# Expert weights of the first token chunk: the second matrix in column slices, the first matrix in two buffers

## What was changed

Only chunk 0 is changed (`pp`). Its second-product weights go into 16 small tiles `w2f[o][j]`: for each of the 8 output slices of 128 columns there are two tiles of 1024 weight rows. Each is one DMA with rows of 128 float32 values, where `w2b`'s DMAs have rows of 512 values. A slice is refilled once its own matmuls of the half before are done. The first-product weights alternate between `w1b` and a new `w1b2`, which lies where `w2b` lies in chunk 1; the load for the next half is issued behind the current half's slices and waits for the first product of the half before. All of these DMAs are on GpSimd, through `E`, and count on one semaphore, `w1l`. Chunk 1 is as before.

```diff
--- before.py
+++ after.py
@@ -143,7 +143,14 @@
     sp_bf = place("sp_bf", [128, T], BF16, B_OFF + 24576)
 
     w1b = place("w1b", [128, NCH, 2048], BF16, A_OFF)
+    w1b2 = place("w1b2", [128, NCH, 2048], BF16, A_OFF + 32768)
     w2b = place("w2b", [128, 16, D], BF16, A_OFF + 32768)
+    W2F_OFF = [(B_OFF + 51200, B_OFF + 53248), (B_OFF + 55296, B_OFF + 59392),
+               (B_OFF + 61440, B_OFF + 63488), (B_OFF + 18432, B_OFF + 26624),
+               (S_OFF + 1024, S_OFF + 5120), (S_OFF + 9216, S_OFF + 13312),
+               (S_OFF + 17408, S_OFF + 21504), (S_OFF + 25600, S_OFF + 29696)]
+    w2f = [[place(f"w2f{s}_{j}", [128, 8, 128], BF16, W2F_OFF[s][j])
+            for j in range(2)] for s in range(8)]
 
     Qh = [place(f"Qh{h}", [65, T], BF16, A_OFF + h * 4096) for h in range(2)]
     Kh = [place(f"Kh{h}", [65, T], BF16, A_OFF + 8192 + h * 4096) for h in range(2)]
@@ -450,11 +457,21 @@
           out=xB[:, :, nts[0] * TS:(nts[-1] + 1) * TS],
           in_=xA[:, :, nts[0] * TS:(nts[-1] + 1) * TS], s="zin")
 
-    def w1_load(e, half, w=()):
+    def w1_load(e, half, buf=None, w=()):
+        if buf is None:
+            buf = w1b
         for dk in range(NCH):
-            E("gpsimd", "dma_start", out=w1b[:, dk, :],
+            E("gpsimd", "dma_start", out=buf[:, dk, :],
               in_=w1_d[e, dk * 128:(dk + 1) * 128, half * 2048:(half + 1) * 2048],
               w=(w if dk == 0 else ()), s="w1l", n=16)
+
+    def w2f_load(e, half, o, w=()):
+        for j in range(2):
+            r0 = half * 2048 + j * 1024
+            E("gpsimd", "dma_start", out=w2f[o][j],
+              in_=w2_d[e, r0:r0 + 1024, o * 128:(o + 1) * 128]
+              .rearrange("(hk p) o -> p hk o", p=128),
+              w=(w if j == 0 else ()), s="w1l", n=16)
 
     def w2_load(e, half, w=()):
         for oc in range(2):
@@ -471,11 +488,31 @@
 
     def moe(ch, hook=None):
         nts = CH_NTS[ch]
-        w1_load(HALVES[0][0], HALVES[0][1], w=(("zin", V("zin")),))
+        pp = (ch == 0)
+        w1done = {}
+        w2done = {}
+        mm2_0 = V("mm2")
+        w1_load(HALVES[0][0], HALVES[0][1], w1b, w=(("zin", V("zin")),))
+        w1done[0] = V("w1l")
         for hi, (e, half) in enumerate(HALVES):
-            w1_tgt = V("w1l")
-            ye_at_start = V("ye")
-            w2_load(e, half, w=(("ye", ye_at_start),))
+            if pp:
+                for o in range(NCH):
+                    if hi == 0:
+                        wo = (("zin", V("zin")),)
+                    else:
+                        wo = (("mm2", mm2_0 + NCH * (hi - 1) + o + 1),)
+                    w2f_load(e, half, o, w=wo)
+                    w2done[(hi, o)] = V("w1l")
+                if hi + 1 < len(HALVES):
+                    e2, h2 = HALVES[hi + 1]
+                    wn = (("zin", V("zin")),) if hi == 0 else \
+                        (("mm1", V("mm1")),)
+                    w1_load(e2, h2, (w1b, w1b2)[(hi + 1) % 2], w=wn)
+                    w1done[hi + 1] = V("w1l")
+            else:
+                ye_at_start = V("ye")
+                w2_load(e, half, w=(("ye", ye_at_start),))
+            w1_tgt = w1done[hi] if pp else V("w1l")
             if half == 0:
                 cl = nts[0] * TS
                 cw = len(nts) * TS
@@ -495,12 +532,13 @@
                 E("scalar", "activation", g_sb, bank(gq), AF.Copy,
                   w=(("gbc", V("gbc")), ("ye", V("ye"))), s="gsc")
                 gsb_tgt = V("gsc")
+                w1u = (w1b, w1b2)[hi % 2] if pp else w1b
                 for hk in range(16):
                     b = hk % 2
                     for dk in range(NCH):
                         hsem = "hes" if hk % 2 == 0 else "hev"
                         E("tensor", "matmul", bank(b),
-                          w1b[:, dk, hk * 128:(hk + 1) * 128],
+                          w1u[:, dk, hk * 128:(hk + 1) * 128],
                           xS[:, dk, lo:lo + TS], start=(dk == 0),
                           stop=(dk == NCH - 1),
                           w=((("w1l", w1_tgt), (hsem, V(hsem)))
@@ -522,10 +560,14 @@
                 he_tgt = (("hes", V("hes")), ("hev", V("hev")))
                 for o in range(NCH):
                     b = 2 + o % 2
-                    w2s = ("w2a", V("w2a")) if o < 4 else ("w2b", V("w2b"))
+                    if pp:
+                        w2s = ("w1l", w2done[(hi, o)])
+                    else:
+                        w2s = ("w2a", V("w2a")) if o < 4 else ("w2b", V("w2b"))
                     for hk in range(16):
-                        E("tensor", "matmul", bank(b),
-                          w2b[:, hk, o * 128:(o + 1) * 128],
+                        wt = (w2f[o][hk // 8][:, hk % 8, :] if pp
+                              else w2b[:, hk, o * 128:(o + 1) * 128])
+                        E("tensor", "matmul", bank(b), wt,
                           hbuf[:, hk, :], start=(hk == 0), stop=(hk == 15),
                           w=(((w2s, ("ye", max(0, V("ye") - 1)))
                               + he_tgt) if hk == 0 else ()),
@@ -538,9 +580,9 @@
                       xB[:, o, lo:lo + TS], ytmp, s="ye")
                     if hook is not None:
                         hook()
-            if hi + 1 < len(HALVES):
+            if not pp and hi + 1 < len(HALVES):
                 e2, h2 = HALVES[hi + 1]
-                w1_load(e2, h2, w=(("mm1", V("mm1")),))
+                w1_load(e2, h2, w1b, w=(("mm1", V("mm1")),))
 
     if stage < 4:
         scan_pump(T - TS)
```

## The program it belongs to

```python
# x_flat: tokens x 1024; w1: (8, 1024, 4096); w2: (8, 4096, 1024); gate: two largest of 8
h = relu(einsum('nd,edh->neh', x_flat, w1) + b1)
y = einsum('neh,eho->neo', h, w2) + b2
out_flat = einsum('ne,neo->no', dense_gate, y)
```

## Baseline

| | |
|---|---|
| time, three runs | 8732.95, 8985.25, 8952.82 us (median 8952.82) |
| the profiled execution's own time | 8710.6 us |
| span in the profile, slowest core | 8709.0 us |
| TensorE (PE) busy | 5784.1 us, 66% |
| GpSimd (POOL) busy | 407.3 us, 5% |
| traffic of the DMA queue that GpSimd fills | 284.33 MB, 21.8% of 16 engines' span |
| window 501 to 2345 us (chunk 0 of the experts): PE busy, granted clock | 1234.62 us, 0.89 |

### Its profile

One profiled execution on the slowest core, in us unless ns is written; L12 is line 12 of the kernel. 1 busy time (PEld: TensorE's weight loads), 2 busy tenths in 40 slices (PEclk: granted clock), 3 DMA queues, 4 the chain that ended last, 5 costly groups with the idle time before them and its releaser, 6 DMA issues.

```text
span 8709.0 us, 83494 instructions; the slowest of 8 cores (8678.5 to 8709.0 us)
## 1 busy us (share of the span) xinstructions
PE 5784.1 (66%) x24427; PEld 2319.4 (27%) x24427; DVE 2788.2 (32%) x4299; ACT 1542.2 (18%) x3342; POOL 407.3 (5%) x612
## 2 busy tenths in 40 slices
PE   2256766666648888888888888844556455645545
PEld 1122222222133333333333333311112111211111
DVE  0011111111232222222222222245554555455555
ACT  2312222222200100000000100112212221221111
POOL 0000000000000000000000000000000000000000
PEclk6579999999859999999999999975556555655677
DMA  1034444544322222233332222200000000000012
GB/s 44 0 55 77 76 77 75 78 76 76 64 38 40 39 39 39 39 47 48 49 47 44 39 39 39 39 9 7 10 10 5 6 10 10 5 5 5 0 17 51
DMA packets 237365, 321.72 MB, mean 37 GB/s; under 512 B 66198, under 2 KB 197782, under 8 KB 234902
## 3 DMA queue, kind: packets, MB, share of 16 engines
q0 software_dynamic: 226560, 284.33, 21.8%
q1 hardware_dynamic: 10390, 32.04, 1.2%
HBM read 583.71 MB, written 8.39 MB: 68 GB/s over the span
## 4 chain that ended last, share of the span: by engine, by line
PE 42%; DMA 25%; DVE 15%; issue 10%; ACT 7%; DVEq 1%; ACTq 0%; SPq 0%; POOLq 0%; PEldq 0%
PE psA L987 34%; DMA w1b<-w 16%; PE psB L987 8%; DMA w2b<-w 8%; DVE mcols L987 4%; ACT tanh_bf L987 4%; ACT PT L987 2%; DVE xA L987 2%; DVE Qpair L987 1%; DVE qraw L987 1%; DVE mtmp L987 1%; DVE rowT L987 1%; DVE mcol L987 1%; ACT rowT L987 1%; DVE xB L987 1%
## 5 line engine op out<-in xcount | busy, mean ns | idle before, releaser
L987 PE MATMUL psA<-xS,w1b 128*128 128x512 bf16 x8192 | 2055.9, 388 | 614.0 <-DMA w1b<-w 595.7
L987 PE MATMUL psA<-hbuf,w2b 128*128 128x512 bf16 x8192 | 1808.0, 383 | 126.0 <-DVE hbuf L987 70.5
L987 DVE TENSOR_SCALAR hbuf<-psA,b1c 128x512 bf16<-128x512 f32 x512 | 384.5, 751 | 2591.5 <-PE psA L987 2591.5
L987 PEld LDWEIGHTS psA<-xS,w1b 128*128 128x128 bf16 x8192 | 758.0, 99 | 1394.9 <-issue 674.1
L987 PEld LDWEIGHTS psA<-hbuf,w2b 128*128 128x128 bf16 x8192 | 795.8, 98 | 1114.5 <-issue 190.5
L987 ACT ACTIVATE tanh_bf<-psB,c_n 128x1 bf16<-128x1 f32 x2047 | 538.8, 263 | 1428.6 <-PE psB L987 1428.6
L987 PE MATMUL psB<-tanh_bf,AT_s 128*128 128x1 bf16 x2047 | 336.7, 164 | 494.1 <-ACT tanh_bf L987 454.0
L987 ACT ACTIVATE hbuf<-psA,b1c 128x512 bf16<-128x512 f32 x512 | 351.9, 687 | 1282.1 <-PE psA L987 1266.5
L987 ACT ACTIVATE PT<-psA 128x512 bf16<-128x512 f32 (+3 forms) x448 | 308.6, 689 | 1024.0 <-PE psA L987 1012.2
L987 PEld LDWEIGHTS psB<-tanh_bf,AT_s 128*128 128x128 bf16 x2047 | 201.7, 99 | 1051.2 <-issue 1039.9
L987 DVE SCALAR_TENSOR_TENSOR ytmp<-psA,b2c,g_sb 128x512 f32<-128x512 f32 x256 | 192.2, 751 | 601.4 <-PE psA L987 601.4
(11 more groups left out here) (152 smaller groups left out, 3577.4 us busy)
## 6 DMA issues: line engine op xcount, KB each, us to landing
w1b<-w POOLq DMA_DIRECT2D x256, 512.0 KB, 5.3
w2b<-w POOLq DMA_DIRECT2D x256, 512.0 KB, 5.4
xA<-xT SPq DMA_DIRECT2D x8, 1024.0 KB, 17.9
out<-ost SPq DMA_DIRECT2D x8, 1024.0 KB, 11.3
xA<-xT SPq DMA_DIRECT2D x8, 768.0 KB, 13.6
Qh<-Qpair SPq DMA_DIRECT2D x16, 256.0 KB, 3.4
Kh<-Qpair SPq DMA_DIRECT2D x16, 256.0 KB, 3.4
wqb<-WqT POOLq DMA_DIRECT2D x16, 128.0 KB, 3.1
```

The source lines that it names most:

```text
L987: ins = getattr(eng_obj, method)(*args, **kw)
```

## Timing with the edit

New time over old: 1.0306, so slower.

| | before | after |
|---|---|---|
| time, median of all runs | 9022.64 us (10 runs) | 9182.7 us (9 runs) |
| lowest run | 8705.6 us | 8957.56 us |
| ratio after to before | | 1.0306, 95% interval 1.024 to 1.0371 |
| span of core 0 | 8678.5 us | 8944.6 us |

In some runs of either kernel the cores of one die or of both were granted a lower TensorE clock and took some per cent longer, so the ratio is of the runs without that, two of the kernel before and four of the changed one. By it the kernel became 3.1% slower; the medians of all runs lie 1.8% apart.

A forecast was written before the change was run, and what follows sets the result against it. GpSimd's chain of loads was to bound chunk 0: sixteen slice tiles 80 us plus w1's 48, 128 us per half, 16 more than now; 240 over 15 cycles less about 8, so 8733 + 232 gives 8965 us, between 8850 and 9180.

The forecast's parts named there:

- One gap: Chunk 0: GpSimd's 21.2 us idle until the first product ends; with TensorE's 16.7 us w1b wait, the gaps taken away.
- the chain that the prediction kept: GpSimd in chunk 0: each load issued only when the one before has landed; needs 128 us per half after the change.
- Price of a slice tile: Chunk 0 w2 loads: 4.5 us landing as for wfb's shape plus 0.5 us, 5.0 us each, sixteen 80 us.
- the loss in chunk 0: Chunk 0: 16 us more per half, 240 us over 15 cycles, less about 8; 232 us added.
- The 8 us that the prediction took off for the last half: Last half of chunk 0: second product trails its slices closely, so about 8 us come off the 240.
- The way to the other side: Chunk 0: slice tiles every 2.8 us or less fit the products' 93 us; about 8450 us; faster by over 2%: 0.06.

## Afterwards

### Why the prediction was right about the direction and the cause, and its range fell short

**The main cause.** GpSimd issues each weight load only when the one before has landed, and the change doubled the number of loads for the second matrix without halving what one costs. Sixteen slice tiles take 80 us per half where eight pieces took 47, so the 16 halves of chunk 0 became limited by this chain, 126.4 us each instead of 110.5, and chunk 0 ended 240.5 us later (2299.5 to 2540.0 us on one core). Two runs show it from both sides. With eight pieces as large as the old ones, and the rest of the change kept but for a coarser release, the kernel took 8497 us, against 8957.56 us for the changed kernel and 8734 us for the kernel before. With the sixteen slices kept, but two loads under way in place of one, it took 8483 us.

**One gap was closed, as forecast, but was worth less than the new pieces.** The prediction let the change take away GpSimd's wait for the end of a product and, by TensorE's own work, TensorE's wait for the first matrix. Before, GpSimd idled some 20 us per half until the first product had ended, 306.3 us in chunk 0; after, no such wait is left. TensorE's wait grew instead, from 16.7 to 32.2 us per half, as follows from the chain that the prediction kept. And the sixteen slices outlast the first product (80 us against 64), so GpSimd's wait would have gone with a single buffer too: with the second buffer taken out the kernel took 8977.2 us and a cycle 127.1 us. The prediction credited this gain to the change as a whole and did not ask which part brings it.

**Price of a slice tile.** Predicted 5.0 us from a load of the same shape in the last stage (4.5 us to land and 0.5 us until the next issue); measured 4.9 to 5.0. The cycle was predicted as 128 us and measured as 127.6 where the trace was read, 126.4 in the mean, 15.9 us more than before against 16 forecast; the loss in chunk 0 as 232 us and measured as 240.5. The 8 us that the prediction took off for the last half hardly showed: from the start of its first product to its last matmul it took 93.6 us before and 92.1 after. A load elsewhere in the same trace with the same rows and columns was a good price list here.

**What a piece costs.** Three shapes measured in the same chain part it. Pieces of 256 rows follow one another every 5.97 us when they read 1 MB (47.75 us for eight) and every 4.65 us when they read 512 KB (74.4 us for sixteen). So 512 KB are worth 1.3 us, and by that slope an estimated 3.3 us of each piece does not go with its bytes. Eight pieces more are then 26 us per half. Going from 256 to 1024 rows per piece adds 0.3 us each, 5 us per half. The sum, 31 us, is the difference between the cycles with slices and with eight pieces (126 and 95).

The Trainium skill, DMA: Bandwidth & Descriptors, section Anatomy of one DMA — SWDGE (gpsimd) path, gives a load that GpSimd issues about 2.0 us plus its bytes over 436e3 per us, and says that the fixed part is mostly the wait for the completion. Counting the bytes read, that is an estimated 4.4 us for 1 MB and 3.2 us for 512 KB. The traces have 5.3 and 4.1 to 4.3 us to landing: the step by size agrees, the fixed part is larger here by about 0.9 to 1.1 us. What the fixed part consists of, no run here shows.

With a second load under way the time from one slice tile's issue to the next fell from 4.9 to 2.9 us.

**The way to the other side.** The prediction said that tiles every 2.8 us or less would let the products set a cycle of 93 us, for about 8450 us. With two loads under way the tiles came every 2.9 us, the cycle was 93.9 us and the time 8483 us. So the figure was sound; the changed kernel did not meet the condition, because its loads still wait for each other.

**What failed: the base of the sum, and with it the upper bound.** The prediction added its 232 us to 8733 us, the lowest of the three runs that it had, because that one agreed with the profiled time, and gave 8965 us, between 8850 and 9180. The median over all runs was 9182.7 us, 2.7 us above the range. As the base for a median 8733 was too low: over ten runs the kernel before had 9022.64 us, 290 us more, and the other two of the three runs had been at 8952.82 and 8985.25 us. On those two the same 232 us give 9185 to 9217 us; a range for the median had to hold them. The increment was not what failed: the lowest run of the changed kernel took 8957.56 us, and the ratio that the forecast implies, 1.027, lies inside the measured interval of 1.024 to 1.0371. The nine runs of the changed kernel lie between 8957.56 and 9337.16 us, so whether their median came out just above 9180 or just below was a matter of luck.

**In chunk 0 TensorE's clock had no part.** The mean granted clock there went from 0.89 to 0.85 of full speed, a mix of its two levels of 1.2 and 2.4 GHz, while TensorE waited longer for weights. The matmuls of the first product were busy 685.2 us after and 684.5 before on the same core, and in the cycle read the two products still took 64 and 30 us, well inside 127.

### What to carry to other kernels

Where each DMA is issued only after the one before has landed, count pieces as well as bytes: here an estimated 3.3 us of each piece did not go with its bytes, so cutting a load into twice as many pieces lengthened it from 47 to 74 us, and to 80 with short rows. Before adding a buffer to take away a wait, ask what ends that wait and whether the new chain of loads would outlast it: beside sixteen slices loaded one at a time the second buffer brought nothing, while with eight pieces and the buffer the kernel took 8497 us against 8734 before. To have small pieces and finer release as well, keep two under way, each with its own semaphore. The finer release itself earned little here: 8483 and 8503 us with slices and two loads under way, 8496 to 8512 with eight pieces released together.

### What was not expected of the hardware

Short rows cost little: pieces of 1024 rows by 128 values followed one another every 4.9 to 5.0 us, pieces of the same size with 256 rows by 512 values every 4.65 us. And two loads under way hindered each other less than they gained: a slice tile landed in 5.2 us instead of 4.3, a piece of the first matrix in 6.6 instead of 5.3, with all eight cores loading at once. More than two under way was not tried.
